# Low halves of eight query blocks: accumulated by DMA onto a negated high half, in place of a VectorE subtraction

## The chip, the cores and the metric

The kernel runs on the 8 cores of one Trainium2 chip. The batch of 16 is divided over the cores, two sequences of 64 rows each, so that each core holds 128 rows of 512 numbers; nothing is exchanged between cores. The time is that of the slowest core in device microseconds (us). TensorE is PE in the profile's rows, its weight load PEld, VectorE is DVE, ScalarE is ACT, GpSimd is POOL, SyncE is SP.

## The reference

A stack of four attention layers and four feed-forward layers on `x` (16x64x512) with a context `ctx` of the same shape, all in float32. Each layer is added to `x` after a layer norm. What the change touches are the query projections of the third and the fourth attention layer (L2 and L3):

```
# L2: 32 heads of 128, 8 key heads; hidden = layernorm(x)
q = (hidden @ Wq.T).reshape(b, 64, 32, 128)      # Wq: 4096 x 512
q = rmsnorm(q, q_norm_w);  k = rmsnorm(ctx @ Wk.T, k_norm_w);  v = ctx @ Wv.T
x = x + softmax(q @ k.T * scale) @ v @ Wo.T
# L3: 32 heads, 4 key heads; keys and values from concat(ctx, layernorm(x))
q = latents @ Wq                                  # Wq: 512 x 4096
x = x + softmax(q @ k.T * scale) @ v @ Wo
```

## The kernel before

**Blocks.** All weights are cut into blocks of 512x512 float32 numbers (1 MB, in SBUF 128 partitions x 2048). The list `STREAM` gives their order: in L1, L2 and L3 the eight query blocks `q 0` to `q 7`, each of four heads, and from the fifth step on, between them, the output blocks `o 0` to `o 7`. SP loads them with line 356 into a ring of ten areas, `w_ring` (`RING = 10`); the load of block n waits until block n-10 has been used.

**Native and split blocks.** TensorE multiplies a block either as it is in float32 (a native block, `stream_raw`, line 1046: each 128x512 product stands as two records in the profile) or split (`stream`): as products of float32r numbers, high by high (line 1028), low by high (1021) and high by low (1015), each with four matmuls of 128x512. Of L2's and L3's queries the blocks 4 to 7 are split, of L1's too; a few key, value and output blocks as well. 23 blocks in all are split (`SPLITTED`).

**Making the halves.** For a split block ACT copies the loaded area, in two pieces of 128x1024, into one of four areas `w_high` (line 390, `high_half`, `high_w`; each piece counts up `w_hi`). DVE then makes the low half (line 692, `low_w`): it subtracts `w_high` from the loaded area, one instruction over 128x2048. The result `w_low` lies in the same bytes as `w_ring` of that slot, so the loaded block is overwritten. TensorE waits for `w_hi` ahead of the first high products and for `w_lo` ahead of the first product with `w_low` (line 1014). One of the four areas is refilled only when TensorE has used the block that lay in it (line 388).

**When.** `SPLIT_AT` says in which step of a layer a block is split: query block 4+i of L2 and L3 in step i, for i = 0 to 3, that is four steps ahead of its use; later steps split output blocks.

**The steps.** Each attention layer runs 12 steps, `attend(lay)`, written out by hand on each engine, and each engine works through its own list strictly in order. Step i multiplies the query block i, and has in parallel the score, the softmax and the output of earlier groups: scores of group i-2, turned probabilities of i-3, output and output projection (`o`) of i-4. On ACT, a step i below 4 of L2 runs: `copy_queries(i-1)` (line 442), `copy_probs(i-3)` (495), `square_heads(i)` (478), `exp_scores(i-2)` (484), `norm_heads` (406, 407), then the split (390), then `values` (470) in steps 1 and 2. Step 4 starts with `copy_o(0)` (503), for which TensorE waits ahead of the output projection `o 0` (line 1326). In L3, a step i below 4 runs the split first, then `copy_queries(i-1)`, `copy_probs(i-3)`, `exp_scores(i-2)`; step 0 has `copy_queries(0)` and the keys ahead of the split. On DVE, `norm_heads` of L2 reduces the squares (751) and scales the rows (753), which frees the bank of the product.

**POOL** has little to do: four memsets, six additions for L1, and a bias addition for F1 and F3 each. It waits in order as well (lines 362 to 377). No DMA is issued on POOL.

Of the kernel before, what the change touches and what calls it, by code (L numbers as in the profile page):

```python
# [13 lines left out]
F32 = mybir.dt.float32  # L14
# [5 lines left out]
ALU = mybir.AluOpType  # L20
ACT = mybir.ActivationFunctionType
# [36 lines left out]
F3 = Ffn("F3", 7, True, True, 8, 16, True, 2.0)  # L58
# [6 lines left out]
def layer_blocks(lay):  # L65

    out = []
    for i in range(STEPS):
        if i < GROUPS:
            out.append((lay, "q", i))  # L70
        if lay == "L3" and i == 0:
            out += [("L3", "k", "x"), ("L3", "v", "x")]
        if lay == "L2" and i in VALUE_STEPS:
            out.append(("L2", "v", VALUE_STEPS.index(i)))
        if 0 <= i - LAG_O:
            out.append((lay, "o", i - LAG_O))
    return out
# [3 lines left out]
STREAM = [("L0", "k"), ("L0", "q"), ("L1", "k", 0), ("L1", "k", 1), ("L1", "v", 0), ("F0", "base"), ("L1", "v", 1)] + layer_blocks("L1")  # L81
# [4 lines left out]
def weight_of(block):  # L86

    return block[:2] if block[0] == "L3" and block[1] != "q" and block[1] != "o" else block


WEIGHTS = list(dict.fromkeys(weight_of(b_) for b_ in STREAM if b_[0] != "F1"))
F1_BLOCK = STREAM.index(("F1", "base"))
RING, HIGH = 10, 4
# [5 lines left out]
def native(block):  # L99

    if block[1] == "q":
        return block[0] == "L0" or block[2] < PLAIN_QUERIES
    if block[1] == "o":
        return block[2] not in SPLIT_OUTPUTS[block[0]]
    return block[1] == "base" or block[2:] == ("x",) or block[0] in ("L0", "L1") or block[:2] == ("L2", "v")


SPLITTED = [b_ for b_ in STREAM if not native(b_)]

SPLIT_AT = {("L1", i_): ("L1", "q", i_ + 2) for i_ in range(PLAIN_QUERIES - 2, GROUPS - 2)}  # L110
SPLIT_AT.update({(lay_, i_): (lay_, "q", i_ + PLAIN_QUERIES) for lay_ in ("L2", "L3") for i_ in range(GROUPS - PLAIN_QUERIES)})
# [33 lines left out]
def build(nc, a, out):  # L145
    with ExitStack() as ctx:
# [3 lines left out]
        def sem(name):  # L150
            return ctx.enter_context(nc.semaphore(name))
# [66 lines left out]
        gate_d, gate_e, gate_a, gate_r = [small[:, 98 + i:99 + i] for i in range(4)]  # L218
        norm_w, tables = small[:, 162:163], small[:, 164:188]
        fn_t, _, _, qn_t, kn_t, norms = [tables.rearrange("p (c r) -> p r c", r=ROWS_IN)[:, i, :] for i in range(ROWS_IN)]  # L220
        gates, gates2 = small[:, 104:132], small[:, 132:160]

# [3 lines left out]
        s_out = sem("out_stored")  # L226
        loaded = [sem(f"loaded{i}") for i in range(RING)]
        f1_ready = sem("f1_ready")
        w_hi, w_lo = sem("w_hi"), sem("w_lo")
        dense_full, dense_free = sem("dense_full"), [sem(f"dense_free{i}") for i in range(2)]  # L230
        rows_ready, turn_full, turn_free = sem("rows_ready"), sem("turn_full"), sem("turn_free")
        ctx_turned, ctx_plain, ctx_hi, ctx_lo, feat_turned = sem("ctx_turned"), sem("ctx_plain"), sem("ctx_hi"), sem("ctx_lo"), sem("feat_turned")
# [16 lines left out]
        def nth(uses, use):  # L249
            return uses.index(use) + 1  # L250

        def slot_loads(n):

            return len([m for m in range(n + 1) if m % RING == n % RING and m != F1_BLOCK])

        def at(*block_):

            return STREAM.index(block_)
# [7 lines left out]
        def used(n):  # L266

            block_ = STREAM[n]
            if block_[1] == "o":
                return wo_done, nth(OUTS, (block_[0], block_[2]))  # L270
            if block_[1] == "base":
                return summed(block_[0])
            return dense_full, nth(DENSE, block_)

        HALVES = [slice(0, BLOCK // 2), slice(BLOCK // 2, BLOCK)]

        def high_area(n):
            return high[SPLITTED.index(STREAM[n]) % HIGH][:, :]

        def low_area(n):  # L280

            return low[n % RING][:, :]

        def by_chunk(area):
            return area.rearrange("p (c n) -> p c n", c=KC)
# [76 lines left out]
        @block.gpsimd  # L362
        def _(pool):
            pool.memset(eps5, 1e-5)
            pool.memset(eps6, 1e-6)
            pool.memset(eps_q, D * 1e-6).then_inc(eps_ready, 1)
            pool.memset(hm[:, :], 0.0).then_inc(zeroed, 1)

            for use in POOL_ADDS:
                m = ROWS.index(use)  # L370
                pool.wait_ge(rotated, nth(ROTATED, use))
                pool.wait_ge(turn_full, nth(TURNS, ROWS[m - 2]))
                nc.gpsimd.tensor_tensor(rows[m % 2][:, :], rope_a[:, :], rope_b[:, :], ALU.add).then_inc(rows_ready, 1)
            for f in (F1, F3):
                pool.wait_ge(xn_ready, f.phase + 1)
                pool.wait_ge(s_bias[f is F3], 16)
                nc.gpsimd.tensor_tensor(x[:, :], x[:, :], bias_rows[f.name][:, :], ALU.add).then_inc(bias_added, 1)
# [3 lines left out]
        def _(act):  # L381
            def high_half(n, j):

                m = SPLITTED.index(STREAM[n])
                if j == 0:
                    act.wait_ge(loaded[n % RING], 16 * slot_loads(n))
                if j == 0 and m >= HIGH:
                    act.wait_ge(*used(STREAM.index(SPLITTED[m - HIGH])))
                half = HALVES[j]
                nc.scalar.activation(high_area(n)[:, half], ring[n % RING][:, half], ACT.Copy).then_inc(w_hi, 1)  # L390

            def high_w(n):
                high_half(n, 0)
                high_half(n, 1)

            steps = [0]

# [171 lines left out]
            def attend(lay):  # L569
                scale = 1.0 if lay != "L3" else float(HD) ** -0.5  # L570
                width = 4 * S if lay != "L3" else 4 * P
                for i in range(STEPS):
                    if lay == "L2" and i < LAG_O:
                        if i >= LAG_Q:
                            copy_queries((lay, i - LAG_Q))
                        if i >= LAG_P:
                            copy_probs((lay, i - LAG_P), width)
                        square_heads((lay, "q", i))
                        if i == 0:
                            turned_keys(lay, 1)  # L580
                        if i >= LAG_S:
                            exp_scores((lay, i - LAG_S), width, scale)
                        norm_heads((lay, "q", i))
                        for n in split_in(lay, i):
                            high_w(n)
                        if i in VALUE_STEPS:
                            values(lay, VALUE_STEPS.index(i))
                        continue
# [86 lines left out]
        def _(dve):  # L675
# [11 lines left out]

            def low_w(n):

                m = SPLITTED.index(STREAM[n])  # L690
                dve.wait_ge(w_hi, 2 * m + 2)
                nc.vector.tensor_tensor(low_area(n), ring[n % RING][:, :], high_area(n).bitcast(F32), ALU.subtract).then_inc(w_lo, 1)  # L692
# [186 lines left out]
            def attend(lay):  # L879
# [35 lines left out]
                for i in range(STEPS):  # L915
# [19 lines left out]
                    if lay == "L1" and not lead and i < GROUPS and not (lay == "L1" and i == LAG_S):  # L935
                        for n in split_in(lay, i):
                            low_w(n)
# [64 lines left out]
        def _(pe):  # L1002
            def stream(dst, n, lhs, first, last, high=None, low=None, between={}):

                whi, wlo = by_chunk(high_area(n)), by_chunk(low_area(n))
                m = SPLITTED.index(STREAM[n])

                def high_low():
                    for c in range(KC):
                        if c == 0:
                            pe.wait_ge(w_lo, m + 1)
                        yield nc.tensor.matmul(dst, lhs(c)[0], wlo[:, c, :], start=False, stop=last and not low and c == KC - 1)  # L1015

                def low_high():
                    for c in range(KC):
                        if low:
                            low(c)  # L1020
                        yield nc.tensor.matmul(dst, lhs(c)[1], whi[:, c, :], start=False, stop=last and bool(low) and c == KC - 1)  # L1021

                for c in range(KC):
                    if c % 2 == 0:
                        pe.wait_ge(w_hi, 2 * m + c // 2 + 1)
                    if high:
                        high(c)
                    nc.tensor.matmul(dst, lhs(c)[0], whi[:, c, :], start=first and c == 0, stop=False)  # L1028
                def both():

                    yield from high_low() if low else low_high()
                    yield from low_high() if low else high_low()

                for c, ins in enumerate(both()):
                    if c in between:
                        between[c]()
                return ins
# [403 lines left out]
```

## Time and profile before

| | us |
|---|---|
| median of 3 runs | 322.03 (321.36 to 325.51) |
| the profiled execution | 321.02 |
| its span, slowest core (core 6) | 319.2 |
| the other cores | 317.7 to 318.8 |

The profile is that of core 6; times in the rows are from the start of its span. 1.8 us of the profiled execution lie outside the span. The granted clock is 1.000 of 2.4 GHz on all cores. A row of the timeline stands for a run of like instructions: its start, how long it reached, the engine and line, output and inputs, how many instructions, and in brackets how long the engine had been idle before and on what. The engines pipeline, so that an instruction can start a little before the one ahead has ended: six copies of 1.05 us each start 0.95 us apart.

### The profile page before, as it was taken

Reading aid. Unit: us, or ns where it says so; the run is one execution under the profiler, and the core shown is the slowest. Engines: PE = TensorE matmul, PEld = TensorE weight load, DVE = VectorE, ACT = ScalarE, POOL = GpSimd, SP = SyncE. Lnnn points to the kernel's source line nnn. Section 1 sums busy time; section 2 is a strip of 40 time slices with the busy share of each in tenths; the row PEclk is TensorE's granted clock in tenths of the full one; section 3 lists DMA queues with packets and bytes.
Section 4 is the critical chain, followed back from the end, with each engine's and each line's share of the span. In section 5 each row is a group of like instructions: output and inputs, shape, how many; then the busy total and the mean of one; then the engine's idle time right before and its main releaser. Section 6 shows DMA issues by size and latency. Waiting matters only on the chain.

```text
span 319.2 us, 3924 instructions; the slowest of 8 cores (317.7 to 319.2 us)
## 1 busy us (share of the span) xinstructions
PE 302.8 (95%) x1398; PEld 175.1 (55%) x1398; DVE 188.7 (59%) x317; ACT 127.9 (40%) x251; POOL 9.5 (3%) x15
## 2 busy tenths in 40 slices
PE   2999999989999999999999999998999999999995
PEld 2345544555556445554455565656444756677872
DVE  1224532799957573457777776664139987656622
ACT  2422312635222542464456654522246445435311
POOL 0000100001111001000000000000000000000010
PEclk9999999999999999999999999999999999999999
DMA  7999999999999468777756775624999665000000
GB/s 179 307 341 290 347 316 338 345 315 308 334 340 318 145 259 274 253 262 266 263 186 223 252 263 181 241 107 124 301 330 332 239 200 197 0 0 2 0 1 33
DMA packets 11967, 71.89 MB, mean 225 GB/s; under 512 B 1462, under 2 KB 2358, under 8 KB 3756
## 3 DMA queue, kind: packets, MB, share of 16 engines
q1 hardware_dynamic: 11792, 71.57, 67.0%
q8 instruction: 11, 0.18, 0.2%
q10 hardware_dynamic: 156, 0.08, 0.1%
q14 instruction: 8, 0.07, 0.1%
HBM read 71.38 MB, written 0.26 MB: 224 GB/s over the span
## 4 chain that ended last, share of the span: by engine, by line
PE 76%; DVE 10%; issue 6%; ACT 5%; DMA 2%; DVEq 0%; ACTq 0%
PE bank L1046 37%; PE bank L1021 6%; PE bank L1028 6%; PE bank L1015 6%; PE o_banks L1266 5%; PE bank L1114 4%; DVE w_low L692 3%; PE bank L1251 2%; ACT w_high L390 2%; PE bank L1276 2%; PE bank L1241 2%; DMA identity<-in_ident 2%; PE bank L1177 1%; PE bank L1098 1%; PE bank L1170 1%
## 5 line engine op out<-in xcount | busy, mean ns | idle before, releaser
L1046 PE MATMUL bank<-w_ring,oT 128*128 128x512 f32 x144 | 68.9, 616 | 0.1
L1046 PE MATMUL bank<-w_ring,l_rows 128*128 128x512 f32 x136 | 63.5, 602 | 2.1 <-ACT l_rows L438 1.6
L692 DVE TENSOR_TENSOR w_low<-w_ring,w_high 128x2048 fp32r<-128x2048 f32 x23 | 52.6, 2288 | 10.4 <-ACT w_high L390 10.3
L390 ACT ACTIVATE w_high<-w_ring 128x1024 fp32r<-128x1024 f32 x46 | 45.8, 1048 | 0.1
L1046 PEld LDWEIGHTS bank<-w_ring,oT 128*128 128x128 f32 x144 | 26.4, 196 | 28.1 <-issue 26.9
L1046 PEld LDWEIGHTS bank<-w_ring,l_rows 128*128 128x128 f32 x136 | 23.9, 190 | 26.3 <-issue 23.8
L442 ACT ACTIVATE qT<-bank 128x512 f32<-128x512 f32 x25 | 14.8, 592 | 41.3 <-PE bank L1114 41.2
L484 ACT ACTIVATE s_sb<-s_sb 128x256 f32<-128x256 f32 (+1 forms) x24 | 11.7, 488 | 30.6 <-DVE s_sb L896 30.5
L1114 PEld LDWEIGHTS bank<-identity,rows 128*128 128x128 f32 x128 | 15.8, 141 | 12.7 <-issue 8.9
L1046 PE MATMUL bank<-w_ring,cT 128*128 128x512 f32 x48 | 22.0, 592 | 0.0
L1266 PE MATMUL o_banks<-pT,v 64*128 64x256 f32 (+1 forms) x96 | 19.6, 413 | 0.9 <-ACT pT L495 0.9
L406 ACT ACTIVATE small<-small 128x1 f32<-128x1 f32 (+1 forms) x21 | 6.2, 296 | 34.8 <-DVE small L702 30.8
L1114 PE MATMUL bank<-identity,rows 128*128 128x128 f32 x128 | 19.3, 273 | 0.9 <-DVE rows L744 0.9
L1266 PEld LDWEIGHTS o_banks<-pT,v 64*128 64x128 f32 (+1 forms) x96 | 10.8, 186 | 14.2 <-issue 8.0
L907 DVE TENSOR_REDUCE small<-s_sb 128x4 f32<-128x256 f32 (+1 forms) x24 | 12.2, 508 | 10.2 <-ACT s_sb L484 8.2
L715 DVE TENSOR_TENSOR x<-bank,x 128x512 f32<-128x512 f32 x8 | 5.5, 692 | 18.5 <-PE bank L1170 9.0
L503 ACT ACTIVATE oT<-o_banks 128x512 f32<-128x512 f32 x17 | 10.1, 591 | 14.4 <-PE o_banks L1266 14.4
L1021 PE MATMUL bank<-w_high,xT_lo 128*128 128x512 f32 x48 | 15.5, 413 | 0.0
L495 ACT ACTIVATE pT<-bank 128x256 f32<-128x256 f32 (+3 forms) x28 | 12.0, 428 | 7.4 <-PE bank L1152 4.3
L1015 PE MATMUL bank<-w_low,xT_hi 128*128 128x512 f32 x48 | 14.7, 408 | 0.0
L1028 PE MATMUL bank<-w_high,xT_hi 128*128 128x512 f32 x48 | 14.5, 424 | 0.0
L913 DVE TENSOR_TENSOR probs<-s_sb,small 128x256 f32<-128x256 f32 (+1 forms) x24 | 13.7, 569 | 0.8
(148 smaller groups left out, 361.8 us busy)
## 6 DMA issues: line engine op xcount, KB each, us to landing
w_ring<-in_w SPq DMA_DIRECT2D x64, 1024.0 KB, 7.9
packed<-in_packed SPq DMA_DIRECT2D x1, 512.0 KB, 25.3
up_F<-in_upF SPq DMA_DIRECT2D x2, 256.0 KB, 20.9
bias_F<-in_biasF SPq DMA_DIRECT2D x2, 256.0 KB, 22.5
gate_w<-in_gF SPq DMA_DIRECT2D x1, 504.0 KB, 20.9
up_F<-in_upF SPq DMA_DIRECT2D x1, 448.0 KB, 25.6
x<-in_x SPq DMA_DIRECT2D x1, 256.0 KB, 3.7
l_rows<-in_ctx SPq DMA_DIRECT2D x1, 256.0 KB, 4.9
```

The lines of the kernel that those rows point to most:

```text
L390: nc.scalar.activation(high_area(n)[:, half], ring[n % RING][:, half], ACT.Copy).then_inc(w_hi, 1)
L442: nc.scalar.activation(dst, src, ACT.Copy, scale=scale).then_inc(turn_free, 1)
L495: nc.scalar.activation(pT[n % 2][0:rows_, 0:width], pt_bank[0:rows_, 0:width], ACT.Copy, scale=scale).then_inc(pt_ready, 1)
L692: nc.vector.tensor_tensor(low_area(n), ring[n % RING][:, :], high_area(n).bitcast(F32), ALU.subtract).then_inc(w_lo, 1)
L907: chain(nc.vector.tensor_reduce(sm, sv, AX_X, ALU.add))
L913: nc.vector.tensor_tensor(dst, sv, rc.unsqueeze(2).to_broadcast([P, 4, w]), ALU.mult).then_inc(p_ready, 1)
L1015: yield nc.tensor.matmul(dst, lhs(c)[0], wlo[:, c, :], start=False, stop=last and not low and c == KC - 1)
L1021: yield nc.tensor.matmul(dst, lhs(c)[1], whi[:, c, :], start=False, stop=last and bool(low) and c == KC - 1)
L1028: nc.tensor.matmul(dst, lhs(c)[0], whi[:, c, :], start=first and c == 0, stop=False)
L1046: ins = nc.tensor.matmul(dst, lhs(c), w[:, c, :], start=first and c == 0, stop=last and c == KC - 1)
L1114: ins = nc.tensor.transpose(dst, part, ident)
L1266: ins_ = nc.tensor.matmul(o_by_batch[:, b, :], of_b, p_[keys, b * 256:(b + 1) * 256] if wide else p_[keys, 0:256], start=True, stop=True)
```

## The change

The low halves of the eight blocks `q 4` to `q 7` of L2 and of L3 (`ADDED`) are no longer made by DVE. ACT, after the two pieces of the high half, writes the negated high half into the area of the loaded block, in two more pieces of 128x1024, each of which waits for its high piece. POOL waits for both and issues a DMA that reads the same 1 MB of weights from memory once more and adds it to that area. TensorE waits for that DMA (`w_added`, one of four semaphores in turn). POOL's eight waits and DMAs stand between its two bias additions. The other 15 split blocks stay as they were.

```diff
+ADDED = [b_ for b_ in SPLITTED if b_[0] in ("L2", "L3") and b_[1] == "q"]
+SUBTRACTED = [b_ for b_ in SPLITTED if b_ not in ADDED]
...
+        def low_ready(n):
+
+            if STREAM[n] in ADDED:
+                i = ADDED.index(STREAM[n])
+                return w_added[i % HIGH], 16 * (i // HIGH + 1)
+            return w_lo, SUBTRACTED.index(STREAM[n]) + 1
...
             for f in (F1, F3):
+                if f is F3:
+                    for i, block_ in enumerate(ADDED):
+                        pool.wait_ge(w_negated, 2 * i + 2)
+                        pool.dma_start(low_area(at(*block_)), a["w"][WEIGHTS.index(block_)], accum_op=ALU.add).then_inc(w_added[i % HIGH], 16)
...
             def high_w(n):
                 high_half(n, 0)
                 high_half(n, 1)
+                if STREAM[n] in ADDED:
+                    for j, half in enumerate(HALVES):
+                        act.wait_ge(w_hi, 2 * SPLITTED.index(STREAM[n]) + j + 1)
+                        nc.scalar.activation(low_area(n)[:, half], high_area(n)[:, half].bitcast(F32), ACT.Copy, scale=-1.0).then_inc(w_negated, 1)
...
             def low_w(n):
 
+                if STREAM[n] in ADDED:
+                    return
...
                         if c == 0:
-                            pe.wait_ge(w_lo, m + 1)
+                            pe.wait_ge(*low_ready(n))
```

## Rows read from the trace of the kernel before

**Rows 1.** The page, part 1: busy time of each engine, its share, instructions.

```profile
PE 302.8 (95%) x1398; PEld 175.1 (55%) x1398; DVE 188.7 (59%) x317; ACT 127.9 (40%) x251; POOL 9.5 (3%) x15
```

**Rows 2.** The page, part 4: the chain that ended last, shares by engine.

```profile
PE 76%; DVE 10%; issue 6%; ACT 5%; DMA 2%; DVEq 0%; ACTq 0%
PE bank L1046 37%; PE bank L1021 6%; PE bank L1028 6%; PE bank L1015 6%; PE o_banks L1266 5%; PE bank L1114 4%; DVE w_low L692 3%; PE bank L1251 2%; ACT w_high L390 2%; PE bank L1276 2%; PE bank L1241 2%; DMA identity<-in_ident 2%; PE bank L1177 1%; PE bank L1098 1%; PE bank L1170 1%
```

**Rows 3.** Waits of PE, 136 to 210 us (L2): total us, times, longest.

```profile
PE o_banks L1266 <- ACT pT L495: 0.6, 1, 0.6
PE bank L1046 <- DVEq L756: 0.5, 1, 0.5
```

**Rows 4.** Waits of PE, 224 to 306 us (L3), the same columns.

```profile
PE o_banks L1266 <- ACT pT L495: 0.3, 1, 0.3
```

**Rows 5.** Groups of instructions: busy us, mean ns | idle us before, releaser.

```profile
L692 DVE TENSOR_TENSOR w_low<-w_ring,w_high 128x2048 fp32r<-128x2048 f32 x23 | 52.6, 2288 | 10.4 <-ACT w_high L390 10.3
L390 ACT ACTIVATE w_high<-w_ring 128x1024 fp32r<-128x1024 f32 x46 | 45.8, 1048 | 0.1
```

**Rows 6.** Timeline of ACT, 132 to 172 us (L2, steps 0 to 4).

```profile
139.50 1.99 ACT L390 ACTIVATE w_high<-w_ring 128x1024 fp32r<-128x1024 f32 x2
141.98 0.60 ACT L442 ACTIVATE qT<-bank 128x512 f32<-128x512 f32 x1 [0.49 <-PE bank L1114]
142.47 0.59 ACT L478 ACTIVATE rope_b<-bank 128x512 f32<-128x512 f32 x1
...
161.86 1.99 ACT L390 ACTIVATE w_high<-w_ring 128x1024 fp32r<-128x1024 f32 x2
163.76 0.57 ACT L503 ACTIVATE oT<-o_banks 128x512 f32<-128x512 f32 x1
```

**Rows 7.** Timeline of DVE, the same stretch.

```profile
141.52 2.29 DVE L692 TENSOR_TENSOR w_low<-w_ring,w_high 128x2048 fp32r<-128x2048 f32 x1 [1.20 <-ACT w_high L390]
143.73 0.68 DVE L751 TENSOR_REDUCE small<-rope_b 128x4 f32<-128x512 f32 x1
```

**Rows 8.** Timeline of PE, the same stretch.

```profile
145.81 1.12 PE L1046 MATMUL bank<-w_ring,l_rows 128*128 128x512 f32 x2 [0.49 <-DVEq L756]
...
160.10 0.39 PE L1015 MATMUL bank<-w_low,xT_hi 128*128 128x512 f32 x1
...
164.43 3.67 PE L1046 MATMUL bank<-w_ring,oT 128*128 128x512 f32 x8
168.69 0.70 PE L1266 MATMUL o_banks<-pT,v 64*128 64x256 f32 x4 [0.58 <-ACT pT L495]
```

**Rows 9.** Timeline of all engines, 232 to 264 us (L3, steps 0 to 4).

```profile
236.78 5.78 ACT L390 ACTIVATE w_high<-w_ring 128x1024 fp32r<-128x1024 f32 x6
...
244.77 0.60 ACT L442 ACTIVATE qT<-bank 128x512 f32<-128x512 f32 x1 [2.20 <-PE bank L1114]
...
246.23 0.63 ACT L484 ACTIVATE s_sb<-s_sb 128x512 f32<-128x512 f32 x1 [0.87 <-DVE s_sb L896]
246.77 1.99 ACT L390 ACTIVATE w_high<-w_ring 128x1024 fp32r<-128x1024 f32 x2
...
247.18 1.09 PE L1241 MATMUL bank<-kT,qT 128*64 128x128 f32 x16
...
249.86 0.60 ACT L442 ACTIVATE qT<-bank 128x512 f32<-128x512 f32 x1 [1.11 <-PE bank L1114]
...
250.35 0.59 ACT L495 ACTIVATE pT<-bank 128x512 f32<-128x512 f32 x1
...
251.20 1.02 PE L1266 MATMUL o_banks<-pT,v 128*128 128x256 f32 x4
```

**Rows 10.** Stretch 240 to 248 us: busy by engine, PE clock, DMA share, GB/s.

```profile
240.00:248.00 8.00, 8.00 (x50) 4.11 (x48) 7.58 (x10) 4.93 (x7) 0.00 (x0) 1.00 0.94 332
```

**Rows 11.** DMA issues of 223 to 225 us: transfer, KB each, us to landing.

```profile
w_ring<-in_w SPq DMA_DIRECT2D x1, 1024.0 KB, 11.3
```

**Rows 12.** DMA issues of 239 to 241 us, the same columns.

```profile
w_ring<-in_w SPq DMA_DIRECT2D x1, 1024.0 KB, 7.4
```

More of the change, by code:

```diff
@@ L228, in build @@
         f1_ready = sem("f1_ready")
-        w_hi, w_lo = sem("w_hi"), sem("w_lo")
+        w_hi, w_lo, w_negated, w_added = sem("w_hi"), sem("w_lo"), sem("w_negated"), [sem(f"w_added{i}") for i in range(HIGH)]
         dense_full, dense_free = sem("dense_full"), [sem(f"dense_free{i}") for i in range(2)]
```

## The prediction

> **What bounds the kernel now.** I read the page's busy times first. TensorE is busy for 302.8 us of 319.2, DVE for 188.7, ACT for 127.9, POOL for 9.5 [rows 1]. An edit that takes work off DVE can only pay where TensorE waits for DVE, directly or through ACT. The chain that ended last seems to say that it does: DVE holds 10% of it, and the subtraction on line 692 alone 3%, some 10 us [rows 2]. The chain is a trap here. It follows releasers backwards, and two engines that run side by side can both carry it; what it gives to DVE is not time in which TensorE stood still. The view that decides is the one of TensorE's own waits. In L2 (136 to 210 us) it waited once for a freed bank, 0.5 us, and once for `copy_probs`, 0.6 us [rows 3]; in L3 (224 to 306 us) it waited 0.3 us for `copy_probs` [rows 4]. Nothing waits for `w_low` itself. So all that a faster DVE could give back in the two layers is 0.5 + 0.6 + 0.3 = 1.4 us, 0.4% of the time.
>
> The other way round, TensorE has no reserve: what is added in front of something it needs, and isn't hidden, lengthens the kernel one for one. So the question is where ACT's new work lies, and I read the timelines of ACT and TensorE side by side in steps 0 to 4 of both layers.
>
> **What is removed.** Eight subtractions of 2.29 us on DVE [rows 5], 18.3 us of busy time, hidden by TensorE except for the share they have in the 1.4 us above.
>
> **What is added on ACT.** Two pieces per block, 16 in all. The trace has no negating copy; the nearest row is the high piece of the same shape, 1.05 us each [rows 5], and six of them in a row took 5.78 us, so one starts (5.78 - 1.05) / 5 = 0.95 us after the last [rows 9]. The waits of the negated pieces on the high pieces cost nothing more: when the first negated piece is up, the second high piece has just been started and the first has ended; one position later the same holds. A bound below is 0 per block (if ACT had a gap there), above 2 x 1.05 us; I take 2 x 0.95 = 1.9 us per block, 15 us in all. Now each place:
>
> *L2, step 0.* The high pieces begin at 139.50. With two more the next instruction, `copy_queries(0)`, begins at 139.50 + 4 x 0.95 = 143.3 instead of 141.98, and the squares behind it at 143.8, ending at 144.4, instead of 142.47 to 143.06 [rows 6]. Before, DVE took the squares up only at 143.73, since its subtraction was in the way [rows 7], and TensorE got its freed bank 2.08 us later, at 145.81 [rows 8]. Now DVE is free at 144.4, and TensorE starts at 144.4 + 2.1 = 146.5: a loss of 0.7 us. Here the removed subtraction pays back some of what ACT loses.
>
> *L2, steps 1 and 2.* The 1.9 us lie ahead of `values` and of the next `copy_queries`, whose source TensorE turns later; ACT was idle for 3.5 us there in each step. Hidden.
>
> *L2, step 3 to 4.* This is the tight place. The high pieces of `q 7` begin at 161.86 and `copy_o(0)` directly behind them at 163.76, ending at 164.33 [rows 6]. TensorE starts the output projection `o 0`, which needs it, at 164.43 [rows 8]: 0.1 us of reserve. Now the pieces begin at 161.86 + 0.7 = 162.6, `copy_o(0)` at 162.6 + 3.8 = 166.4, its end is 166.95, and TensorE starts at 167.05, 2.6 us late (the 0.7 is in it). Behind it the old wait of 0.58 us ahead of 168.69 [rows 8] disappears, since its releaser, `copy_probs(1)`, isn't later than before: DVE, without the subtraction, has the scores shifted earlier. Net for L2: 2.6 - 0.6 = 2.0 us.
>
> *L3, steps 0 to 2.* The six high pieces run back to back from 236.78 [rows 9]. In L3 the split stands ahead of `copy_queries`. Twelve pieces end the block at 236.78 + 12 x 0.95 = 248.1, so `copy_queries(1)` begins there, not at 244.77, and ends at 248.7. TensorE wanted it for the scores at 247.18 [rows 9] and gets it at 248.8: 1.6 us late. *Step 3.* `exp_scores(0)` follows at 248.6, the four pieces of `q 7` from 249.2 to 253.0, then `copy_queries(2)`, and `copy_probs(0)` from 253.4 to 254.0. Before, it ran at 250.35 and TensorE began the output of group 0 at 251.20 [rows 9]; now at 254.1, 2.9 us late in all. The old wait of 0.3 us for the next `copy_probs` [rows 4] goes. Net for L3: 2.6 us.
>
> Sum on ACT's account: 2.0 + 2.6 = 4.6 us. The waiting instructions on ACT hold back nothing else that isn't in this count; behind step 4 of each layer ACT's list is what it was.
>
> **What is added on POOL and the DMA engines.** Eight DMAs of 1 MB, 8.4 MB on top of 71.9. POOL's queue has only F3's bias addition behind them, and the last of them is issued before L3's outputs, so this holds nobody. What counts is the time from the negated pieces to the landing. A plain load issued at 239 to 241 us took 7.4 us to land [rows 12], one in the worst of the backlog 11.3 us [rows 11]. An adding DMA has no row. Below, it is a plain one: 7.4. Above, it takes everything twice in the worst backlog: 22.6. I take a plain landing plus one more transfer of 1.05 MB at 332 GB/s [rows 10], 3.2 us: 10.6 us. The tightest deadline is L3's `q 4`: negated at 236.78 + 3.8 + 0.1 = 240.7, needed (the first low product, 0.4 us ahead of the output of group 0) at 253.7. That is 13.0 us, so it is hidden with 2.4 us left. If ACT weren't late itself, TensorE would have asked at 251.0 and 10.3 us would have been the limit. L2's `q 4` has from 143.4 to 160.10 [rows 8] + 0.7 = 160.8, 17.4 us; the others have over 20, since from `q 5` on the low product stands last in a block.
>
> The stretch 224 to 248 us is the one where the engines have nothing to spare (0.94 busy at 332 GB/s at its end [rows 10]). The Trainium skill (Collectives: The Full Stack, part 3, on the bandwidth ceiling) says that an add within a DMA costs no arithmetic time but needs two source reads, so that it ran at about half the rate of a copy. By it the transfer of 3.2 us would be 6.3 us, which is the assumption that I made from the rows, and it speaks against the change where the engines are full.
>
> **Rivals.**
>
> *The DMA is late at L3's `q 4`.* For it: it shares the engines with SP's loads until about 250 us, and the row of 223 to 225 shows what a backlog does to a landing. If landing takes twice the 7.4 us, 14.8 us, it is 1.8 us late and the sum is 4.6 + 1.8 = 6.4 us: 328.4 us. At 22.6 us it is 9.6 us late: 336.2 us; L2's `q 4` would then be 5.2 us late too, of which 2.6 only take the place of ACT's delay: about 339 us. It decides from 13 us on. The Trainium skill (DMA: Bandwidth & Descriptors, on issuing engines) states that transfers issued by different engines interleave on the same 16 DMA engines; no row here has two busy queues.
>
> *Not slower: ACT's pieces are hidden.* It would need 3.8 us of reserve at `copy_o(0)` or at L3's queries. For it: ACT is idle in 60% of the span, and it had 2.20 us of idle time ahead of 244.77 [rows 9]. Against it: the reserve at the two places is 0.1 us and 1.8 us. If it were so, the 1.4 us of waits might go: 322.0 - 1.4 = 320.6 us.
>
> *One of the two stalls doesn't arise*, for instance because the turned queries wait for something else already: 2.0 or 2.6 us, 324.0 to 324.6 us.
>
> **How the numbers follow.** Against the profiled execution's own 321.02 us the sum gives 325.6. The median of the runs is 322.03, 1.0 above it, so the prediction is 322.03 + 4.6 = 326.6 us, 1.4% slower. The bound for faster or slower is 2%, about what a measurement of this kernel can tell from no change: 315.6 and 328.5 us. Chances: the forecast 0.50, with 325.3 to 328.3 as its own range; a late DMA 0.33, from 327 up, over 328.5 in nearly all; one stall only 0.10; not slower 0.07. The range from 322.0 to 334.0 leaves out a hidden ACT and the worst backlog. Faster by over 2% would need more than the waits there are: 0.02. Slower by over 2%: most of the late DMA and a little of the forecast's upper edge, 0.36. Within 2%: 0.62.
>
> **What would show it.** ACT's row of pieces in L3 from about 237 to 248 us; TensorE waiting for `copy_o` ahead of `o 0` in L2, about 1.9 us, and in L3 for line 442 about 1.6 us and for line 495 about 1.3 us; 4 DVE subtractions fewer in each layer with no gain to see. A wait of TensorE for a DMA ahead of line 1015 in L3's `q 4` is the rival. It is wrong if the waits of TensorE in 136 to 270 us are as short as before, or if they stand at other lines.

## The result, and the profile after

| | before | after |
|---|---|---|
| median of the runs | 321.69 us (4 runs) | 329.92 us (4 runs) |
| ratio to before, 95% interval | | 1.0233 (1.0186 to 1.0281) |
| the profiled execution | 321.02 | 330.02 |
| span, slowest core | 319.2 | 328.2 (core 3) |
| spans of the cores | 317.7 to 319.2 | 321.8 to 328.2 |

One of the four executions after took 347.65 us in a slower state, in which two of its cores show a clock of 0.91, and the ratios here and below, not the medians, leave such executions out.

The kernel became 2.3% slower; whether by over 2% stays open, since the interval runs from 1.9% to 2.8%. 326.6 us was forecast, with a range of 322.0 to 334.0, and "within 2%" as the likelier case. The profile after is that of core 3, and its lines answer to [rows 1, 2]: the page, parts 1, 3 (two of the queues), 4 and 6 (two of the issues).

```profile
PE 306.5 (93%) x1398; PEld 176.8 (54%) x1398; DVE 171.8 (52%) x309; ACT 142.9 (44%) x267; POOL 16.6 (5%) x23
...
q1 hardware_dynamic: 11792, 71.57, 67.0%
q0 software_dynamic: 1152, 8.39, 12.5%
...
PE 81%; DMA 6%; ACT 5%; DVE 4%; issue 4%; DVEq 0%; ACTq 0%
...
w_ring<-in_w SPq DMA_DIRECT2D x64, 1024.0 KB, 12.9
w_low<-in_w POOLq DMA_DIRECT2D x8, 1024.0 KB, 13.8
```

DVE is relieved of 17 us, ACT has 15 us more, as intended. But TensorE's busy time, for exactly the same 1398 matmuls, has grown too, on this core from 302.3 to 306.5 us. The work being the same, it ran more slowly in places. The view of the cores shows how unequal they have become. Core 3 and core 7 are compared below: in L2 their waits are the same to 0.1 us, in L3 core 3 waited 2.7 us for a DMA where core 7 waited 0.9 us for the probabilities:

```profile
core 3: 328.2 us, clock 0.988
...
core 7: 322.3 us, clock 1.000
```

The waits of TensorE on core 3, first in 136 to 210 us (L2), then in 224 to 306 us (L3), against [rows 3, 4]:

```profile
PE bank L1065 <- issue: 1.9, 1, 1.9
PE bank L1065 <- DVEq L775: 1.3, 1, 1.3
...
PE bank L1034 <- DMA w_low<-in_w: 2.7, 1, 2.7
PE bank L1260 <- ACT qT L459: 1.5, 1, 1.5
```

The two waits for `copy_probs` are gone on this core (cores 1, 2 and 7 have one of 0.7 to 0.9 us in L3). In their place stand the two that ACT's pieces cause (`issue` in the first row is the wait for `copy_o(0)`, as the timeline below shows), 0.8 us more for the freed bank, and a wait for the adding DMA. The timelines of core 3 in L2, ACT and then TensorE, answer to [rows 6, 8]:

```profile
162.06 1.99 ACT L403 ACTIVATE w_high<-w_ring 128x1024 fp32r<-128x1024 f32 x2
163.96 1.99 ACT L411 ACTIVATE w_low<-w_high 128x1024 fp32r<-128x1024 f32 x2
165.86 0.57 ACT L520 ACTIVATE oT<-o_banks 128x512 f32<-128x512 f32 x1
```

```profile
166.53 5.37 PE L1065 MATMUL bank<-w_ring,oT 128*128 128x512 f32 x8 [1.92 <-issue]
```

`copy_o(0)` begins 3.80 us after the first high piece, where 3.8 was forecast, and TensorE starts 0.1 us behind its end. But then `o 0` lasts 5.37 us, not the 3.67 of [rows 8]. Core 7 had the same wait and none of the slowness:

```profile
165.64 3.67 PE L1065 MATMUL bank<-w_ring,oT 128*128 128x512 f32 x8 [1.92 <-issue]
```

In L3, core 3, all of ACT's added work and what follows it, against [rows 9]:

```profile
239.92 2.00 ACT L403 ACTIVATE w_high<-w_ring 128x1024 fp32r<-128x1024 f32 x2
...
249.39 1.99 ACT L411 ACTIVATE w_low<-w_high 128x1024 fp32r<-128x1024 f32 x2
251.28 0.58 ACT L459 ACTIVATE qT<-bank 128x512 f32<-128x512 f32 x1
...
256.55 0.59 ACT L512 ACTIVATE pT<-bank 128x512 f32<-128x512 f32 x1
```

```profile
251.92 1.09 PE L1260 MATMUL bank<-kT,qT 128*64 128x128 f32 x16 [1.53 <-ACT qT L459]
...
258.52 0.50 PE L1034 MATMUL bank<-w_low,xT_hi 128*128 128x512 f32 x1 [2.66 <-DMA w_low<-in_w]
258.87 1.76 PE L1285 MATMUL o_banks<-pT,v 128*128 128x256 f32 x4
```

The probabilities end at 257.14, so TensorE would have stood still until 257.2 in any case; the DMA made it about 1.7 us more. The output behind it took 1.76 us where 1.02 is usual [rows 9]. Three stretches in windows (busy by engine, clock, DMA share, GB/s), core 3, show clock and DMA engines together:

```profile
160.00:176.00 16.00, 14.08 (x76) 7.94 (x76) 8.93 (x16) 10.29 (x20) 0.86 (x1) 0.89 1.02 288
236.00:252.00 16.00, 14.47 (x55) 6.77 (x55) 4.74 (x7) 12.72 (x17) 2.05 (x3) 1.00 1.01 316
252.00:264.00 12.00, 9.34 (x58) 6.72 (x59) 5.96 (x11) 6.26 (x9) 1.40 (x2) 0.86 1.02 281
```

The mean clock is 0.89 and 0.86 in the two stretches behind long waits: part of each ran at 1.2 GHz in place of 2.4. Core 7 has 1.00 in both. The clock of a slow stretch costs (5.37 - 3.67) = 1.7 us. In L2 the cores 2, 3 and 6 fell. In L3 only core 3 did, behind a wait of 2.66 us; cores 0 and 4 had waits of 2.3 and 2.1 us there and did not fall.

### The profile page after: what moved, and what is told of

Read it like the earlier page. It is cut to its first block, busy times and chain, and to the rows that moved or that the text cites. A ratio compares the mean times of both kernels' runs of the same rounds, so it can differ in the third digit from the quotient of the medians.

```text
span 328.2 us, 3940 instructions; the slowest of 8 cores (321.8 to 328.2 us)
## 1 busy us (share of the span) xinstructions
PE 306.5 (93%) x1398; PEld 176.8 (54%) x1398; DVE 171.8 (52%) x309; ACT 142.9 (44%) x267; POOL 16.6 (5%) x23
## 3 DMA queue, kind: packets, MB, share of 16 engines
q1 hardware_dynamic: 11792, 71.57, 67.0%
q0 software_dynamic: 1152, 8.39, 12.5%
## 4 chain that ended last, share of the span: by engine, by line
PE 81%; DMA 6%; ACT 5%; DVE 4%; issue 4%; DVEq 0%; ACTq 0%
PE bank L1065 39%; PE bank L1034 7%; PE bank L1040 7%; PE bank L1047 6%; PE o_banks L1285 5%; PE bank L1133 4%; DMA w_low<-in_w 4%; PE bank L1270 2%; PE bank L1260 2%; PE bank L1295 2%; ACT w_high L403 2%; PE bank L1196 1%; DMA identity<-in_ident 1%; PE bank L1117 1%; PE bank L1189 1%
## 5 line engine op out<-in xcount | busy, mean ns | idle before, releaser
L1065 PE MATMUL bank<-w_ring,oT 128*128 128x512 f32 x144 | 70.8, 631 | 2.0 <-issue 1.9
L711 DVE TENSOR_TENSOR w_low<-w_ring,w_high 128x2048 fp32r<-128x2048 f32 x15 | 34.3, 2289 | 10.0 <-ACT w_high L403 9.9
L459 ACT ACTIVATE qT<-bank 128x512 f32<-128x512 f32 x25 | 14.8, 592 | 33.8 <-PE bank L1133 33.7
L520 ACT ACTIVATE oT<-o_banks 128x512 f32<-128x512 f32 x17 | 10.1, 595 | 19.8 <-PE o_banks L1285 19.8
L1034 PE MATMUL bank<-w_low,xT_hi 128*128 128x512 f32 x48 | 15.4, 423 | 2.7 <-DMA w_low<-in_w 2.7
L770 DVE TENSOR_REDUCE small<-rope_b 128x4 f32<-128x512 f32 x10 | 6.9, 686 | 20.3 <-ACT rope_b L495 20.3
L411 ACT ACTIVATE w_low<-w_high 128x1024 fp32r<-128x1024 f32 x16 | 15.9, 1046 | 0.0
## 6 DMA issues: line engine op xcount, KB each, us to landing
w_ring<-in_w SPq DMA_DIRECT2D x64, 1024.0 KB, 12.9
```

The costliest lines, as they stand in the source:

```text
L411: nc.scalar.activation(low_area(n)[:, half], high_area(n)[:, half].bitcast(F32), ACT.Copy, scale=-1.0).then_inc(w_negated, 1)
L459: nc.scalar.activation(dst, src, ACT.Copy, scale=scale).then_inc(turn_free, 1)
L1065: ins = nc.tensor.matmul(dst, lhs(c), w[:, c, :], start=first and c == 0, stop=last and c == KC - 1)
```

## The experiments

My theory after the result had three parts: ACT's pieces stand in front of two things TensorE needs (4.6 us); the adding DMA for L3's `q 4` is late (up to 2 us); and behind the waits some cores fall to the lower clock (1.7 us each time). The rivals: the traffic of the DMAs is the main cost, or the load of the chip lowers the clock, whatever the waits. All ratios are to the kernel before, run beside them on the same chip (321.06 us for e1 to e4, 321.33 for e5 to e8, 321.18 for e9 and e10).

### e1: without the DMAs

```diff
-                        pool.wait_ge(w_negated, 2 * i + 2)
-                        pool.dma_start(..., accum_op=ALU.add).then_inc(w_added[i % HIGH], 16)
+                        pass
...
-                return w_added[i % HIGH], 16 * (i // HIGH + 1)
+                return w_negated, 2 * ADDED.index(STREAM[n]) + 2
```

> The changed kernel without its eight DMAs on POOL; TensorE waits for the negated pieces instead. Left out of the computation: nothing is added, the low halves of these eight blocks are just the negated high ones. Theory (ACT's added pieces are the main cost, and each TensorE wait of about 1.9 us also brings a stretch at the lower clock): 326 to 328 us; TensorE still waits 1.9 us ahead of output block 0 of L2 and 1.5 us for the turned queries in L3, plus about 1.3 us for line 512's probabilities, no wait ahead of line 1034; the eight records of output block 0 in L2 last about 5.4 us in place of 3.7. Rival (the adding DMAs and their traffic are the main cost): at most 324 us.

Measured: 327.42 us, ratio 1.0197 (1.0140 to 1.0254). 6.4 us of the loss are there without a single added byte of traffic. All cores wait 1.9 us, 1.5 us and, now that no DMA is late, 1.1 us for the probabilities. Five cores keep the full clock and have spans of 321.7 to 323.2 us; three fell to the lower one behind the 1.9 us wait (`o 0` in 5.37 us) and have 324.6 to 325.5. This is the profile's view of the cores:

```profile
core 0: 321.7 us, clock 1.000
...
core 6: 325.5 us, clock 0.994
```

The time is inside the expected 326 to 328 us, but the 5.4 us for `o 0` were expected on every core and hold for three. Since the time is that of the slowest core, one that fell sets it in this execution.

### e2: plain copies in place of adding ones

```diff
-...a["w"][WEIGHTS.index(block_)], accum_op=ALU.add).then_inc(w_added[i % HIGH], 16)
+...a["w"][WEIGHTS.index(block_)]).then_inc(w_added[i % HIGH], 16)
```

> The changed kernel with the eight DMAs on POOL as plain copies, which overwrite the negated half. Left out of the computation: the addition, the low halves are the weights themselves. Theory that the add reads two sources and doubles its transfer: the copies land about 3 to 5 us earlier than the 13.8 us of the adding ones, the wait ahead of line 1034 (1.7 to 2.7 us where it was) is gone, and the slowest core is at 326 to 328 us. Rival (the copies land as late, because the full DMA engines are shared and the POOL queue is slow by itself): median landing over 12 us and a time of 329 to 330 us.

Measured: 327.77 us, ratio 1.0194 (1.0138 to 1.0249). The page, parts 3 and 6:

```profile
q0 software_dynamic: 1152, 8.39, 8.7%
...
w_ring<-in_w SPq DMA_DIRECT2D x64, 1024.0 KB, 10.9
w_low<-in_w POOLq DMA_DIRECT2D x8, 1024.0 KB, 11.6
```

The engines' time for the same 8.39 MB is 8.7% of a span of 325.7 us, against 12.5% of 328.2 for the adding ones: 28.3 against 41.0 us, or 3.5 against 5.1 us a transfer. The add costs 1.45 times a copy, less than the doubling I had assumed. It lands 2.2 us later than a copy in the median, where 3 to 5 us were expected. The wait ahead of the low product is gone on seven cores and 0.6 us on one. For L3's `q 4` the copy landed after 7.8 to 12.3 us on the eight cores, 10.1 in the mean, the adding DMA after 11.6 to 14.4, 12.9 in the mean. So it is the add that brings the landing past its deadline of some 13 us; but the copies are slower than the 7.4 us of [rows 12] as well, and so have their part in it. The copies alone, with 8.4 MB more traffic, cost no measurable time over e1 without any (327.77 and 327.42 us); in time the add is the step from 1.0194 to 1.0233, whose intervals overlap.

### e3: the pieces moved behind what TensorE needs

```diff
+            def negated(lay, q, j):
+                n = at(lay, "q", q)
+                if STREAM[n] in ADDED:
+                    act.wait_ge(w_hi, 2 * SPLITTED.index(STREAM[n]) + j + 1)
+                    nc.scalar.activation(low_area(n)[:, HALVES[j]], ..., scale=-1.0).then_inc(w_negated, 1)
...
+                        if i == 1:
+                            negated(lay, 4, 0)
                         norm_heads((lay, "q", i))
+                        if i >= 1:
+                            for j in range(1 if i == 1 else 0, 2):
+                                negated(lay, i + 3, j)
                         for n in split_in(lay, i):
                             high_w(n)
...
```

The lines for `q 7` in L2 (behind `copy_o(0)`) and for L3 are left out here.

> The changed kernel with all its work, but ACT's negated pieces moved behind what TensorE waits for: in L2 behind the next step's squares and head norms and behind copy_o(0), in L3 the split of query blocks 6 and 7 behind the queries, exponentials and copy_o(0) of their steps. Theory: TensorE's waits at output block 0 of L2, for line 459's queries and for the freed bank (1.9, 1.5 and 0.7 us) go, and so does the slow stretch in L2; the wait for the DMA ahead of the first low product of L3's query block 4 grows to about 3 us, since it is now asked for at 251 us of the old schedule: 324 to 326.5 us. Rival (ACT's load itself or the traffic is the cost, wherever it lies): 329 to 330 us.

Measured: 328.36 us, ratio 1.0222 (1.0156 to 1.0289): a miss. The waits for the freed bank and for the queries are gone, but not the one at `o 0`: it is 1.9 us on four cores and 0.4 to 0.6 us on the four that had stood still 1.0 to 1.2 us for a DMA shortly before. ACT's timeline (core 0) shows that my own edit kept it: the pieces of `q 6`, moved a step back, now lie in front of `copy_o(0)` in place of those of `q 7`.

```profile
159.39 1.99 ACT L413 ACTIVATE w_low<-w_high 128x1024 fp32r<-128x1024 f32 x2
161.29 1.98 ACT L403 ACTIVATE w_high<-w_ring 128x1024 fp32r<-128x1024 f32 x2
163.18 0.57 ACT L522 ACTIVATE oT<-o_banks 128x512 f32<-128x512 f32 x1
```

And with ACT out of the way in L3, the DMA alone sets that place (core 6, waits of TensorE in L3), in the part of the expectation that held:

```profile
PE bank L1056 <- DMA w_low<-in_w: 3.2, 1, 3.2
```

In L2 the first block's DMA, issued later now, was late by 1.2 us on this core as well. Both `q 4` are thus out of reach, with their pieces in these places, for a DMA that needs some 14 us (13.4 to 14.8 in the medians of the cores).

### e4: the wait filled with matmuls

```diff
                         if g == 0:
                             pe.wait_ge(x_added, SUMS.index(lay))
+                            if lay == "L2":
+                                for _ in range(8):
+                                    nc.tensor.matmul(sum_bank[:, :], cT[0][:, 0, :], cT[0].rearrange("p c r -> p (c r)"), start=True, stop=True)
```

> The changed kernel with eight extra matmuls of 128x512 (about 1.8 us, results overwritten) in TensorE's list just ahead of output block 0 of L2, inside the wait of 1.9 us. Theory (the lower clock follows from the wait): the wait shrinks to about 0.1 us, output block 0 runs in 3.7 us on every core in place of 5.4, and the time falls by about 1.7 us to 327.5 to 328.5. Rival (the clock drops for another reason, the load on the chip): output block 0 as slow as before and no gain, 329 to 331 us.

Measured: 327.11 us, ratio 1.0192 (1.0135 to 1.0249), a little under the expected 327.5 to 328.5 and 2.8 us under the changed kernel's 329.92, though those were measured on different occasions; relative to the kernel before the loss went from 2.33% to 1.92%, and the intervals overlap. What decides is the timeline, here of core 3:

```profile
164.56 2.10 PE L1329 MATMUL bank<-cT_hi 128*128 128x512 f32 x8
166.67 3.70 PE L1065 MATMUL bank<-w_ring,oT 128*128 128x512 f32 x8
```

`o 0` begins when it did and takes 3.70 us on all eight cores. The cores' clocks are 0.998 to 1.000 in all four executions of e4, 32 cores in all; in the three of the changed kernel that its ratio uses, 11 of 24 cores have 0.995 or less, the lowest 0.988. The work around it, the DMAs among it, is the same, so that the load of the chip isn't the cause in L2; it is the standing still. Standing still isn't enough, though: in L3, where the waits of 1.5 us and of up to 2.0 us stood as before, no core fell in e4.

### e5 and e6: one layer at a time

```diff
-ADDED = [b_ for b_ in SPLITTED if b_[0] in ("L2", "L3") and b_[1] == "q"]
+ADDED = [b_ for b_ in SPLITTED if b_[0] == "L2" and b_[1] == "q"]      # e5; "L3" in e6
```

> The change in L2 alone; L3 as in the kernel before. Theory (the losses of the two layers are separate and add up): TensorE waits 1.9 us ahead of output block 0 and 1.2 us for the freed bank, no other wait is new; 2.0 us more without the clock, 3.7 us on cores where output block 0 falls to the lower clock: 323.5 to 325.5 us. Rival (the loss is one of the L3 stretch): within 1 us of the kernel before.

> The change in L3 alone; L2 as in the kernel before. Theory: TensorE waits 1.5 us for line 459's queries and 1 to 3 us for the DMA or for line 512; 2.6 us more where the DMA is in time, up to 5.5 us where it is 1.5 us late and the clock drops behind the wait: 323.5 to 326.5 us. With e5 the two losses should add up to that of the changed kernel, 8 us, within 2 us. Rival (the loss needs both): both runs lose clearly less than half of it.

Measured: L2 alone 325.50 us, ratio 1.0128 (1.0070 to 1.0186); L3 alone 324.98 us, ratio 1.0105 (1.0054 to 1.0156). The losses are 4.2 and 3.7 us and add up to 7.8, beside 8.2 for both. In e5 the cores divide cleanly, with the same waits on each up to 0.5 us:

```profile
core 0: 319.4 us, clock 0.999
core 1: 320.5 us, clock 1.000
core 2: 322.9 us, clock 0.995
...
core 6: 323.1 us, clock 0.995
core 7: 319.5 us, clock 1.000
```

The three that didn't fall (cores 0, 1 and 7) are 1.5, 1.7 and 1.1 us over their spans of before (317.9, 318.8 and 318.4 us), where 2.0 was worked out for ACT in L2. The other five (2 to 6) are 3.9 to 4.6 us over theirs: the 1.7 us of the clock, and some 1 us that they had lost long before L2. The first eight records over a weight block, some 11 us into the span, took them 6.11 to 6.71 us and the other three 5.47 to 5.54.

How long these first records took goes together with which cores fell. In the four profiled executions with the wait of 1.9 us at the same place (the changed kernel, e1, e2, e5), the 17 cores that fell behind it had taken 5.98 to 6.76 us for these first records, the 15 that did not 5.11 to 5.73. In e3, where the same wait comes some 1.5 to 2 us earlier, it is otherwise: core 0, with 5.34 us, fell and core 7, with 6.58, did not. That speaks for the moment of the wait having a part in it, beside its length; by which rule a core falls or not, no run here shows.

In e6 two cores fell (0 and 2), behind waits of 2.1 and 2.4 us for L3's DMA.

### e7: what is freeing DVE worth? POOL subtracts

```diff
-                        pool.wait_ge(w_negated, 2 * i + 2)
-                        pool.dma_start(...)
+                        pool.wait_ge(w_hi, 2 * SPLITTED.index(block_) + 2)
+                        n = at(*block_)
+                        nc.gpsimd.tensor_tensor(low_area(n), ring[n % RING][:, :], high_area(n).bitcast(F32), ALU.subtract).then_inc(w_negated, 1)
...
```

The negated pieces go from ACT's list, and TensorE waits for POOL's count (left out here).

> DVE relieved of the same eight subtractions, which POOL makes instead: no DMA and no negated pieces. Theory (TensorE hardly waits for DVE, so freeing it is worth at most the 1.4 us of waits in L2 and L3): 319.7 to 321.2 us beside a kernel before of 321.1. POOL's subtraction should take 4 x 1.27 = 5.1 us by the rate of its 128x512 addition. Rival (the share of the chain that the subtraction holds, 3% or 10 us, is to be had): under 316 us.

Measured: 322.41 us, ratio 1.0025 (0.9990 to 1.0060), above the expected 319.7 to 321.2. The rival with its 10 us is dead, but my gain isn't there either. POOL's subtraction takes 4.7 us, and TensorE waits for none of them; what went wrong stands in DVE's timeline (core 4) and in TensorE's waits in L2:

```profile
163.65 3.87 DVE L911 TENSOR_TENSOR s_sb<-s_sb,small 128x256 f32<-128x256 f32 x1
```

```profile
PE o_banks L1281 <- ACT pT L508: 1.9, 1, 1.9
```

The shift of the scores, 0.43 us before, took 3.2 to 3.9 us in the three places where it fell beside POOL's subtraction. It delayed `copy_probs`, TensorE waited 1.9 us, and on seven of eight cores the mean clock fell to 0.993 to 0.995. The Trainium skill (SBUF — State Buffer, on who interferes with whom) says that a DVE instruction with both inputs in SBUF contends with a GpSimd instruction that reads SBUF; the trace agrees, with a ninefold duration at the worst.

### e8, e9 and e10: six blocks, all of ACT's pieces in its gaps

```diff
-ADDED = [b_ for b_ in SPLITTED if b_[0] in ("L2", "L3") and b_[1] == "q"]
+ADDED = [b_ for b_ in SPLITTED if b_[0] in ("L2", "L3") and b_[1] == "q" and b_[2] > 4]
...
                         if i in VALUE_STEPS:
                             values(lay, VALUE_STEPS.index(i))
+                            negated(lay, i + 4, 0)
+                            negated(lay, i + 4, 1)
...
+                        if lay == "L2" and i == LAG_O:      # behind the head norms of step 4
+                            negated(lay, 7, 0)
+                            negated(lay, 7, 1)
```

In L3 the pieces of `q 6` and `q 7` stand as in e3: behind the queries, the exponentials and `copy_o(0)`. e9 is the same with `ADDED = []`, e10 is e8 again beside it.

> The adding DMA for query blocks 5, 6 and 7 of both layers, block 4 by DVE's subtraction as before, and every negated piece in a gap of ACT: in L2 behind values of the same step and, for block 7, behind the head norms of step 4; in L3 behind the queries, exponentials and copy_o(0). In the reordered kernel before it, the 1.9 us wait at output block 0 stood, since the pieces of block 6 lay ahead of copy_o(0) in their turn. Theory: none of the changed kernel's waits is left, the clock stays up, and the time is that of the kernel before less 0 to 1.2 us: 319.9 to 321.5 us. Rival (8.4 MB of further traffic costs by itself): 323 us or more with six blocks, without a wait at those places.

> The list of ACT of run e8 (in L3 the split of query blocks 6 and 7 behind the queries, exponentials and copy_o(0)), but no block added by DMA: DVE subtracts all. Theory (the gain of e8 is that DVE's six subtractions no longer lie ahead of the probabilities that TensorE waited 0.6 and 0.3 us for): the waits for line 512's counterpart stand as before and the time is that of the kernel before within 0.5 us, about 1 us above e8. Rival (the gain came from the new order of ACT): as fast as e8, and in L3 no wait.

> The kernel of run e8 once more, beside e9 on the same chip. Theory: 0.3 to 0.6% under the kernel before, with TensorE's waits ahead of line 1285's counterpart gone in L2 and L3. Rival (e8 was a chance result): within 0.2% of the kernel before.

Measured: e8 319.86 us, ratio 0.9958 (0.9923 to 0.9993); e10 320.02 us, ratio 0.9959 (0.9927 to 0.9990), as expected; e9 322.23 us, ratio 1.0029 (1.0000 to 1.0058), 1.05 us over the kernel before where at most 0.5 was expected, and 2.2 to 2.4 over the six blocks where 1 was. Waits of TensorE in e8 (core 6), L2 and then L3:

```profile
PE bank L1088 <- DVEq L798: 0.5, 1, 0.5
...
PE bank L1088 <- ACT l_rows L457: 0.3, 1, 0.3
```

and in e9 (core 1), L3:

```profile
PE o_banks L1308 <- ACT pT L514: 1.4, 1, 1.4
```

Both waits for `copy_probs` have gone from e8, no other has come, and the clock stays at 0.999 to 1.000 in this execution. The adding DMAs land no sooner (12.8 us in the median) and TensorE waits for none of them, as each has some 20 us. e9 shows that the gain isn't the new order: alone, the order makes the L3 wait longer, 1.4 us in place of 0.3, since a DVE subtraction then stands in front of the scores (from 254.96 to 257.25 us on core 1, with the reduction of the scores, line 937, directly behind it). The change as a whole, in this form, is worth 1.3 us against the kernel before (321.33 - 319.86 = 1.5 and 321.18 - 320.02 = 1.2), the size of the 1.4 us that TensorE's waits had bounded. Against e9, which has the same order of ACT, it is 2.2 us (322.23 - 320.02); about half of that undoes what the order alone had cost. It beats both kernels, the one before by 0.4%.

## Why the prediction was right or wrong

*TensorE's waits bound the gain, not the chain's share of DVE:* right. e8 and e10 won 1.2 to 1.5 us of the 1.4. The bank's 0.5 us stayed, so that only 0.9 us of waits went; the intervals of the two ratios reach from 0.2 to 2.5 us and don't tell 0.9 from 1.3. Nothing won 10.

*ACT's account, 4.6 us:* right in its places and nearly in size. 3.8 us from the high pieces to `copy_o(0)` were forecast and measured; the wait at `o 0` is 1.9 us, at the queries 1.5 (1.6 forecast), at the probabilities 1.1 in e1 (1.3 forecast), the bank 0.7 to 0.8 more (0.7). The cores at full clock show it undisturbed: core 7 went from 318.4 to 322.3 us, 3.9 us.

*"It is hidden with 2.4 us left":* wrong, and this is the first step that failed. The landing was taken as 10.6 us, a plain one of 7.4 and 3.2 for the add. On core 3 it was 14.4 us for L3's `q 4`, and 11.8 to 13.2 in L2. The 3.2 us for the add were not too little: in the mean over the cores it cost 2.8 us at this place (12.9 against 10.1, e2). The mis-sized term is the plain landing: the copies from POOL, with no add, took 10.1 us there and not 7.4. The 7.4 us came from a stretch with one queue alone. With two queues at work both were slower, SP's loads too: in the median 7.9 us before and 7.1 in e1, without POOL's DMAs, but 10.9 in e2 and 12.9 in the changed kernel. The deadline was right: 13.0 us forecast, 12.8 found (244.1 to 256.9 us, the latter 0.4 us ahead of 257.2). So the rival of the late DMA came true, at the size it was given: 1.8 us forecast, about 1.7 on core 3. It wasn't late on all cores: cores 1, 2 and 7 show no such wait.

*What the sum left out: the clock.* No term, and no rival, priced what comes behind a TensorE that stands still. A wait was counted at its length. On some cores a wait of 1.9 us or more costs 1.7 us on top. Core 3 had it twice within the layers. Its bill, against its own 317.7 us of before, is: idle time 21.7 - 15.4 = 6.3 us, busy time 306.5 - 302.3 = 4.2 us, together the 10.5 us of difference. Of the 4.2 us, 3.4 are the two slow stretches. The rest lies at the start, where the change does nothing: the first eight records over a weight block took 6.20 us in place of 5.27. It differs in this way from core to core in the kernel before as well (5.16 to 6.50 us).

*The forecast class:* 1.4% was forecast and 2.3% measured. The 4.6 us of ACT and 1.7 of the DMA make 328.0 from this comparison's 321.69, which leaves 1.9 us, about one slow stretch. The forecast's own range, 325.3 to 328.3, was missed by 1.6 us. The whole range held the result because it made room for the late DMA, at 0.33; of the 3.6 us of loss above ACT's 4.6, some 1.9 are a cost that it had not named, so that the range was in part lucky.

## What to carry to other kernels

Before you move work to an engine "with room", read its list in order and find what stands behind the new work. ACT was idle for 60% of the span and had 0.1 us of reserve at the place where it mattered; the same work for six of the eight blocks, in its gaps (e8), held up nothing, and a loss of 8 us became a gain of 1.3.

A stall of TensorE is to be priced with what may follow it at the lower clock, and on eight cores it is enough that one of them falls. If the stall can't be avoided, idle matmuls in it can keep the clock (e4).

A DMA's landing time read where one queue is at work is too short when a second queue joins: here 7.4 us became 11.6 to 14.4 us at the tightest place, and up to 24.0 us for a later block on core 3, which its deadline could bear. Give such a DMA the blocks whose deadlines lie far off, as those from `q 5` on did.

## What the runs showed of the hardware

- A wait of TensorE of 1.92 us is followed on some cores by a stretch at half the clock, in which eight records of 128x512 take 5.37 us in place of 3.67, and on others, after the same wait, by none. In the changed kernel, e1, e2 and e5 the two kinds stood side by side in one execution, and the cores that fell were those whose first eight records had taken longest (e5); why is not shown. With the wait filled none of the eight cores fell.
- An adding DMA of 1 MB from memory into SBUF took 5.1 us of the 16 engines' time, a plain one from the same queue 3.5 us, SP's loads, at 67% of 328.2 us for 71.57 MB, 3.2 us. The Trainium skill (Collectives: The Full Stack, part 3, on the bandwidth ceiling) has a collective with an add at half the rate of one that copies; the measured ratio of the engines' time here is 1.45, and the measurement decides.
- POOL needs 0.9 to 1.0 us to issue such a DMA, 0.5 us for the plain one of e2.
- A POOL subtraction over 128x2048 float32 took 4.7 us, and a DVE operation with two SBUF inputs beside it 3.2 to 3.9 us in place of 0.43.
